# Expert products with w1 and w3 as three fp32r products from split weights

### What is the reference?

```python
x = hidden_states.reshape(-1, H)                    # 1024 x 256
weights = probs * mask                              # top 2 of 8
for e in range(E):                                  # E = 8, I = 512
    h = jax.nn.silu(x @ w1[e]) * (x @ w3[e])        # 256 -> 512, twice
    out = out + h @ w2[e] * weights[:, e:e + 1]     # 512 -> 256
```

### What does the change do?

w1 and w3 go into one tile. For each slot ScalarE rounds the expert's w1 and w3 to fp32r (two casts of 128 x 1024), and VectorE subtracts these from the fp32 weights and writes the remainders as fp32r. The slot's turned rows are split in the same way. TensorE then makes three fp32r products (high by high, high by low, low by high) for each of the two halves of the contraction and each of w1 and w3: twelve matmuls of 512 columns in a slot. For slot 0 the hidden product now comes ahead of the turning of slot 1's rows.

```diff
-        w1_sb = sb("w1_sb", [P, E, KT, I])
-        w3_sb = sb("w3_sb", [P, E, KT, I])
+        w13_sb = sb("w13_sb", [P, E, 2, KT, I])
+        w13_hi = sb("w13_hi", [P, 2, 2, KT * I], F32R)
+        w13_lo = sb("w13_lo", [P, 2, 2, KT * I], F32R)
...
-                    pe.wait_ge(xt_ready, n)
+                    pe.wait_ge(xt_split, n)
...
             def hidden(n, par):
-                e = pe.value_load(slot_expert[0:1, bass.ds(n, 1)], min_val=0, max_val=E - 1)
-                pe.wait_ge(e_loaded, 48 * (e + 1))
-                pe.wait_ge(xt_ready, n + 1)
+                pe.wait_ge(xt_split, n + 1)
                 if least(n, 2):
                     pe.wait_ge(hid_ready, n - 1)
-                for bk, w in ((h1_bank, w1_sb), (h3_bank, w3_sb)):
-                    for k in range(KT):
-                        m = pe.matmul(bk[par][:], xsT[:, par, k, :],
-                                      w[:, bass.ds(e, 1), k, :].rearrange("p e i -> p (e i)"), start=k == 0, stop=k == KT - 1)
+                for i, bk in enumerate((h1_bank, h3_bank)):
+                    pe.wait_ge(w_split, 2 * n + i + 1)
+                    trio = [(k, l, r) for k in range(KT) for l, r in ((xsT_hi, w13_hi), (xsT_hi, w13_lo), (xsT_lo, w13_hi))]
+                    for j, (k, l, r) in enumerate(trio):
+                        m = pe.matmul(bk[par][:], l[:, par, k, :], r[:, par, i, k * I:(k + 1) * I],
+                                      start=j == 0, stop=j == len(trio) - 1)
                     m.then_inc(h_done, 1)
...
             turn_rows(0, 0)
+            hidden(0, 0)
             turn_rows(1, 1)
-            hidden(0, 0)
...
-                act.copy(xsT[:, par].rearrange("p k c -> p (k c)"), xt_bank[:, 0:KT * P]).then_inc(xt_ready, 1)
+                act.copy(xsT_hi[:, par].rearrange("p k c -> p (k c)"), xt_bank[:, 0:KT * P]).then_inc(xt_ready, 1)
+
+            def weights_high(n, par):
+                e = act.value_load(slot_expert[0:1, bass.ds(n, 1)], min_val=0, max_val=E - 1)
+                act.wait_ge(e_loaded, 48 * (e + 1))
+                for i in range(2):
+                    if least(n, 2):
+                        act.wait_ge(h_done, 2 * (n - 2) + i + 1)
+                        act.wait_ge(w_split, 2 * (n - 2) + i + 1)
+                    act.copy(w13_hi[:, par, i, :], w13_sb[:, bass.ds(e, 1), i].rearrange("p e k i -> p (e k i)")).then_inc(w_high, 1)
 
+            act.wait_ge(slots_known, 1)
+            weights_high(0, 0)
             rows_turned(0, 0)
+            weights_high(1, 1)
             rows_turned(1, 1)
...
                     rows_turned(n + 2, par)
+                    weights_high(n + 2, par)
                 act.wait_ge(ht_done, n + 1)
...
+            def rows_rest(n, par):
+                dve.wait_ge(xt_ready, n + 1)
+                if least(n, 2):
+                    dve.wait_ge(h_done, 2 * (n - 2) + 2)
+                dve.tensor_tensor(xsT_lo[:, par].rearrange("p k c -> p (k c)"), xt_bank[:, 0:KT * P],
+                                  xsT_hi[:, par].rearrange("p k c -> p (k c)"), ALU.subtract).then_inc(xt_split, 1)
+
+            def weights_rest(n, par):
+                e = dve.value_load(slot_expert[0:1, bass.ds(n, 1)], min_val=0, max_val=E - 1)
+                for i in range(2):
+                    dve.wait_ge(w_high, 2 * n + i + 1)
+                    if least(n, 2):
+                        dve.wait_ge(h_done, 2 * (n - 2) + i + 1)
+                    dve.tensor_tensor(w13_lo[:, par, i, :], w13_sb[:, bass.ds(e, 1), i].rearrange("p e k i -> p (e k i)"),
+                                      w13_hi[:, par, i, :], ALU.subtract).then_inc(w_split, 1)
...
                 dve.tensor_tensor(hid[:, par, :], h3_bank[par][:], act_h[:, par, :], ALU.mult).then_inc(hid_ready, 1)
+                if not isinstance(n, int) or n + 2 < SLOTS:
+                    rows_rest(n + 2, par)
+                    weights_rest(n + 2, par)
                 if least(n, 1):
                     take_y(n - 1, 1 - par)
 
+            dve.wait_ge(slots_known, 1)
+            weights_rest(0, 0)
+            dve.wait_ge(scales_found, 1)
+            dve.tensor_copy(row_scale[:], y_bank[0][:, 0:SLOTS]).then_inc(scales_known, 1)
+            rows_rest(0, 0)
+            weights_rest(1, 1)
+            rows_rest(1, 1)
+            dve.wait_ge(scales_known, 1)
```

More of the change, by code:

```diff
@@ L1184, in experts @@
         xs = sb("xs", [P, 2, H])
-        xsT = sb("xsT", [P, 2, KT, P])
+        xsT_hi = sb("xsT_hi", [P, 2, KT, P], F32R)
+        xsT_lo = sb("xsT_lo", [P, 2, KT, P], F32R)
         act_h = sb("act_h", [P, 2, I])
@@ L1203, in experts @@
         hat_stored, placed, tokens_found, tokens_known = sem("hat_stored"), sem("placed"), sem("tokens_found"), sem("tokens_known")
-        xt_done, xt_ready = sem("xt_done"), sem("xt_ready")
+        xt_done, xt_ready, xt_split = sem("xt_done"), sem("xt_ready"), sem("xt_split")
+        w_high, w_split = sem("w_high"), sem("w_split")
         h_done, silu_done, hid_ready, ht_done, ht_ready, y_done, y_copied = (
@@ L1242, in _ @@
             with sp.Fori(0, E) as e:
-                sp.dma_start(w1_sb[:, bass.ds(e, 1)].rearrange("p e k i -> p (e k) i"),
+                sp.dma_start(w13_sb[:, bass.ds(e, 1), 0].rearrange("p e k i -> p (e k) i"),
                              w1[bass.ds(e, 1)].rearrange("e (k p) i -> p (e k) i", p=P)).then_inc(e_loaded, 16)
-                sp.dma_start(w3_sb[:, bass.ds(e, 1)].rearrange("p e k i -> p (e k) i"),
+                sp.dma_start(w13_sb[:, bass.ds(e, 1), 1].rearrange("p e k i -> p (e k) i"),
                              w3[bass.ds(e, 1)].rearrange("e (k p) i -> p (e k) i", p=P)).then_inc(e_loaded, 16)
@@ L1487, in _ @@
             m.then_inc(weighed, 1)
-            dve.wait_ge(scales_found, 1)
-            dve.tensor_copy(row_scale[:], y_bank[0][:, 0:SLOTS]).then_inc(scales_known, 1)
-            dve.wait_ge(scales_known, 1)
+            def rows_rest(n, par):
[12 more added lines that the diff above has]
+                                      w13_hi[:, par, i, :], ALU.subtract).then_inc(w_split, 1)
             def take_y(n, par):
```

### Where does the old version spend its time?

How to read it: one execution, slowest core, us unless ns; L and a number is a source line. 1 busy time by engine, 2 the same in 40 slices (tenths; PEclk the granted TensorE clock), 3 DMA queues, 4 the chain that set the end, 5 groups by cost and what they waited for, 6 DMA issues and landing times. The chain is left out here.

```text
span 788.6 us, 14977 instructions
## 1 busy us (share of the span) xinstructions
PE 683.1 (87%) x4662; PEld 592.0 (75%) x4663; DVE 516.3 (65%) x1267; ACT 505.9 (64%) x1871; POOL 475.1 (60%) x662
## 2 busy tenths in 40 slices
PE   1776999999999999999999999999765189999992
PEld 0665899899899989989988998999655146666661
DVE  6675888788888878879878887777762701211211
ACT  4876788888888887987887888878641022222220
POOL 5778677676677677677776777775540023443422
PEclk9988999999999999999999999999995579999997
DMA  6100101100010010001001001000005677232223
GB/s 191 55 0 28 54 1 28 55 1 28 1 54 3 27 54 1 29 4 52 28 1 54 1 29 54 1 1 2 1 0 159 212 231 240 49 46 47 40 34 73
DMA packets 36500, 38.90 MB, mean 49 GB/s; under 512 B 2784, under 2 KB 31328, under 8 KB 36416
## 3 DMA queue, kind: packets, MB, share of 16 engines
q1 hardware_dynamic: 32016, 32.02, 12.7%
q0 software_dynamic: 4416, 6.03, 4.7%
HBM read 32.67 MB, written 6.42 MB: 50 GB/s over the span
## 5 line engine op out<-in xcount | busy, mean ns | idle before, releaser
L966 POOL TENSOR_SCALAR shared<-shared,rsum 128x256 f32<-128x256 f32 x256 | 175.1, 695 | 39.6 <-DVE rsum L667 34.1
L468 ACT ACTIVATE shared<-s,nmax 128x256 f32<-128x256 f32 x256 | 121.1, 489 | 5.1 <-DVE nmax L662 5.1
L482 ACT ACTIVATE shared<-t,head_w 128x512 f32<-128x512 f32 (+1 forms) x124 | 80.7, 683 | 46.2 <-PE t L306 46.2
L981 POOL TENSOR_SCALAR cq<-y 128x512 fp32r<-128x512 f16 x64 | 39.8, 623 | 108.0 <-DVE y L683 108.0
L672 DVE TENSOR_TENSOR pt_lo<-t,pt_hi 128x512 fp32r<-128x512 f32 x128 | 87.4, 682 | 25.4 <-ACT pt_hi L474 25.4
L474 ACT CAST pt_hi<-t 128x512 fp32r<-128x512 f32 x128 | 75.1, 586 | 39.4 <-PE t L294 39.3
L294 PE MATMUL t<-ident,shared 128*128 128x128 f32 x512 | 80.4, 280 | 18.9 <-DVE pt_lo L672 13.8
L960 POOL TENSOR_TENSOR rstd<-rstd,half 128x6 f32<-128x6 f32 x64 | 86.5, 1351 | 5.3
L1275 PE MATMUL h<-w_sb,xsT 128*128 x184 | 85.1, 607 | 0.5 <-ACT xsT L1382 0.5
L662 DVE TENSOR_REDUCE nmax<-s 128x2 f32<-128x512 f32 x128 | 84.2, 679 | 0.0
L294 PEld LDWEIGHTS t<-ident,shared 128*128 128x128 f32 x512 | 58.5, 142 | 33.2 <-POOL shared L966 23.5
(11 more groups left out here) (206 smaller groups left out, 1788.7 us busy)
## 6 DMA issues: line engine op xcount, KB each, us to landing
w_sb<-in_w SPq DMA_DIRECT2D x24, 512.0 KB
spare<-in_wT SPq DMA_DIRECT2D x16, 256.0 KB, 2.9
wp_raw<-in_wpT SPq DMA_DIRECT2D x16, 256.0 KB, 2.9
spare<-in_wT SPq DMA_DIRECT2D x16, 128.0 KB, 3.1
spare<-in_wkvT SPq DMA_DIRECT2D x16, 128.0 KB, 3.0
spare<-in_x SPq DMA_DIRECT2D x1, 1024.0 KB, 5.4
x_hat<-acc SPq DMA_DIRECT2D x1, 1024.0 KB, 4.9
row_sum<-spare SPq DMA_DIRECT2D x1, 1024.0 KB, 7.7
```

Of the source, the lines that this page charges most:

```text
L468: e = act.activation(probs[:, st, h * S:(h + 1) * S], s_bank[st][:, h * S:(h + 1) * S], ACT.Exp, bias=nmax[:, st, h:h + 1], accum_out=psum ...
L482: m = act.activation(qk[:, at + c0:at + c0 + n], src[:, c0:c0 + n], ACT.Identity, scale=head_w[:, 2 * w:2 * w + 1], bias=head_w[:, 2 * w + ...
L966: m = pool.tensor_scalar(probs[:, st, c], probs[:, st, c], rsum[:, st, h:h + 1], 1.0, ALU.mult, ALU.mult)
```

### How long did it take before?

| what | value |
|---|---|
| median of 3 runs | 790.62 us (790.06 to 791.88) |
| the profiled execution | 790.44 us, span 788.6 us |
| granted clock over the span | 0.952 |
| PE busy over the span | 683.1 us (87%) |
| DVE, ACT, POOL busy | 516.3, 505.9, 475.1 us |
| 700 to 740 us: PE, DVE, ACT busy | 40.00, 7.85, 10.20 us, granted clock 1.00 |

### What was expected?

TensorE (PE) was taken to bound the expert stage: 0.65 us less a slot over 23 slots gives 15 us, less about 1 us for the first slots, so 790.6 - 14 = 776.6 us, range 771 to 786 us.

### Faster or slower?

Run time went down by 1.5%.

The changed kernel takes 779.36 us (median of 4 runs, 778.37 to 780.86) against 790.34 us before (789.26 to 791.88). The ratio is 0.9849, 95% interval 0.9829 to 0.9868: faster by about 11 us, 1.5%. The profiled execution has a span of 776.5 us, against 788.6 us.

A forecast was written before the change was run, and what follows sets the result against it.

The forecast's parts named there:

- PE sets the pace of a slot: Expert stage: PE is busy throughout each slot and sets the end; its slot falls from 5.82 to about 5.17 us.
- Twelve fp32r matmuls in place of four fp32 ones cost 2.78 us a slot: Expert stage, product with w1 and w3: 0.232 us per matmul, 2.78 us instead of 3.43, 0.65 us less a slot.
- ScalarE's casts and VectorE's subtractions hide beside PE: Expert slots: ScalarE about 3.7 us, VectorE about 4.7 us, both under 5.17; casts 1.04 us each, subtractions at most 1.57.
- The feared loop: Expert slots: VectorE waits for turned rows and first cast, slot 6.1 us, kernel near 797 us; chance of slower 0.10.
- About 1 us lost in the first slots: Start of the expert stage: splitting not yet ahead and clock low, so about 1 us is taken off the gain.
- what follows PE was taken as unchanged: End of the kernel: the forecast went from PE's slots to 776.6 us with no term for work after PE.

### Why was the prediction right, and the term it left out?

The prediction was 776.6 us with a range of 771 to 786, a gain of 14 us; measured were 779.36 us, a gain of 11 us. Its main cause is shown, and two terms are missing from its sum, one of which is what failed.

**PE sets the pace of a slot: right.** PE was busy for all of the 40 us between 700 and 740 us before and after, at full granted clock. A slot fell from 5.82 to 5.19 us; forecast were 5.17.

**Twelve fp32r matmuls in place of four fp32 ones cost 2.78 us a slot: right.** They start 0.233 us apart, 2.80 us for twelve, where the four fp32 matmuls took 3.43 us. This is the main cause of the measured outcome: 0.63 us x 23 = 14.5 us. With the splitting left in place and the fp32 matmuls put back, the product with w1 and w3 took 3.43 us again and the slot 5.82 us, and the kernel took 792.87 us, 1.0039 of the time before: all of the gain was gone. In the changed kernel PE finished its part of the expert stage, counted from the first gather, in 131.45 us instead of 146.16, a gain of 14.7 us.

**ScalarE's casts and VectorE's subtractions hide beside PE: right for PE in the slots.** A cast took 1.05 us (forecast 1.04), a subtraction 1.22 us (bound 1.57). The feared loop, in which VectorE waits for the rows and the first cast and needs 6.1 us a slot, did not come: VectorE was busy for 29.34 of 40 us and waited 5.8 us in that stretch for casts, 0.75 us a slot, and PE never waited for it there.

**About 1 us lost in the first slots: no net loss is seen, and a term was missing here.** PE did wait there, 1.0 us for the row remainders and 1.5 us for a gather. But the change also puts the product of slot 0 ahead of the turning of slot 1's rows, and PE's first product starts 4.8 us after the first gather instead of 8.3 us. That this lead makes up for the waits is read from the traces; the new order was not run by itself. PE's gain of 14.7 us up to its last matmul is as much as the full 23 slots give.

**The step that failed: what follows PE was taken as unchanged.** The sum went from PE's slots to the end of the kernel and had no term for the scatters, each of which must wait for the one before it. Before the change a scatter landed 3.8 us after its issue (the median from 690 to 745 us) and the next could start 0.7 us later, 4.5 us together, beside a slot of 5.82 us: the room was 1.3 us. The change takes 0.63 us of it by the faster pace. Two early scatters that landed late, while the experts' weights were loading, put the chain behind PE, and that pushed the later ones into the time of VectorE's subtractions, where the issue of a scatter takes 2.18 us instead of 1.59 us and the landing comes 4.4 us after it starts. At 5.18 us a scatter against 5.19 us a slot the backlog stayed while the slots repeated: the span ended 15.83 us after PE instead of 13.45, so 2.4 us of 14.7 were given back, and 12.3 us are left in the profiled stage. The runs bear it out. With the weights' subtractions left out after the first two slots the issue took 1.59 us and the span ended 13.65 us after PE. With a second accumulator, so that a scatter waits only for the one two slots earlier, the span ended 10.76 us after PE and the kernel took 771.12 us, with the subtractions still running; the second accumulator is not added to the output there. With eight products instead of twelve (the row remainder's product left out) the kernel took 775.58 us, only 4 us less, though PE's work fell by 0.93 us a slot; with the second accumulator as well it took 757.88 us.

That the number came within 3 us is in part luck: the 1 us taken off for the first slots, a net loss that did not come, stands in for part of the 2.4 us that the scatters gave back.

What stays open: with the subtractions left out, the time of the whole kernel (777.95 us) did not differ clearly from the changed kernel's. Its profiled stage is 1.8 us shorter, although PE waited 1.3 us there for a late gather. So the 2.4 us are shown in the traces and by the second accumulator, which also shortens the end, but not by the time without the subtractions. Nor is it settled where 2 of the 3 us lie by which the kernel with the splitting and the fp32 matmuls was slower than the one before, nor why the medians differ by 11.0 us where the profiled stages differ by 12.3 us.

On why the two engines meet, the Trainium skill, in "SBUF — State Buffer", section "Who interferes with whom", says that a VectorE instruction with two SBUF inputs contends with a GpSimd instruction that reads SBUF. The traces agree as to the pair: a GpSimd issue that overlaps the subtraction took 2.18 us on average instead of 1.59 (scatter) or 1.66 to 1.72 instead of 0.99 (gather), and the casts on ScalarE did nothing. No run shows which port it is. The same section says that `tensor_tensor`, the operation of this subtraction, did not stall DMA in its probe; here the issue of indirect DMAs was stretched by 0.6 to 0.7 us on average, and the measurement decides.

### What carries over to other kernels?

Where a faster stage feeds a serial chain, such as accumulating scatters that wait for one another, put the chain's own period (issue, landing, next start) beside the new period of the stage before the gain is summed. Here the chain needed 4.5 us beside a slot of 5.82 us. Of these 1.3 us of room the new pace took 0.63 us and the stretched issue 0.6 us, and nothing was left to work off two late landings. The idle time of 2.9 us that GpSimd showed ahead of each scatter is not that room, as part of it is the landing of the scatter before. Price new matmuls by the distance between starts in a row of like ones (0.233 us), not by the duration of one record (0.40 us). Where GpSimd issues DMAs, ask which of them will fall into VectorE's new two-input operations, and let it be one that nothing waits for.

### What did the runs show of the hardware?

- An fp32r matmul of 128 x 128 on 512 columns starts every 0.233 us at full granted clock, an fp32 one of the same size every 0.86 us (3.43 us for four): three fp32r products cost 0.70 us, less than one fp32 product.
- A subtraction on VectorE with both inputs in SBUF (128 x 1024) stretches the issue of an indirect DMA on GpSimd that overlaps it, by 0.6 to 0.7 us on average and by up to 1.0 us in the kernel with eight products (2.61 us for a scatter). In the five kernels that subtract in every slot it was the one of scatter and gather that fell into it; one scatter that started together with the subtraction, at 675.80 us of the kernel with eight products, took 1.57 us all the same. A cast of the same 1024 columns on ScalarE does not stretch it. Nor does the subtraction of the row remainders (128 x 256, 0.41 us), which reads one input from PSUM, the memory that matmuls write: it overlapped scatters of 1.59 us.
- Most scatters that were issued while the experts' weights were loading took 6.2 to 7.9 us to the start of a next one that waited for them, instead of about 4.5 us.
